# Normed rows through PSUM: which engine adds the input, which the constant row, in a graph layer

### Which function is being tuned?

```python
h = jnp.maximum(_layernorm(x, axis=-1), 0.0)          # x: 100000 x 256 f32
hw = h @ W_in2f
Wij = (ssp(edge_attr @ Wf1 + bf1) @ Wf2 + bf2) * edge_weight   # 25000 edges
m = segment_sum(hw[dst] * Wij, src, num_segments=100000)
m = ssp(m @ Wo1 + bo1) @ Wo2 + bo2                    # ssp(x) = softplus(x) - log 2
return x + (h + m)
```

### Which lines change?

ScalarE writes the normed rows of a part into the two banks of `ps_u` instead of `hs`, a bank at a time, once VectorE has emptied that bank. TensorE adds the constant row on each bank (one bf16 matmul that accumulates). VectorE adds x from SBUF to each bank and writes `hs`. The identity products of x and the two adds of part 3 go away. The orders on the engines change with it: on ScalarE `keep_rows` comes after the first stream part and `copy_proj`, and part 3 after the copies of `h_t`; on TensorE part 3 comes after the projection, part 0 after `filter_2`, part 1 after `turn_edges`; on VectorE the statistics come in halves, the variance ahead of part 2, part 3 in the next quad's turn. `lone_parts` is made with one band instead of two.

```diff
+            def norm_stream(q, b):
+                g = 2 * q + b // 2
+                for k in range(KC):
+                    part = 8 * q + 2 * b + k
+                    if part < KC:
+                        act.wait_ge(lone_opened, 1)
+                    else:
+                        act.wait_ge(part_summed, part - KC + 1)
+                    for i in range(2):
+                        a = (b % 2) * 4 + 2 * k + i
+                        c = (b // 2) * GA + a
+                        ins = act.activation(ps_u[:, k, bass.ts(i, F)], xs[:, g % XS, a], ACT.Relu,
+                                             bias=shift[:, q % 2, c:c + 1], scale=rstd[:, q % 2, c:c + 1])
+                    ins.then_inc(stream_normed, 1)
...
             for q in range(QUADS):
+                norm_edges(q)
+                norm_stream(q, 0)
+                if q:
+                    copy_proj(q - 1)
                 if q >= 2:
                     keep_rows(q - 2)
-                norm_edges(q)
-                norm_stream(q, 0)
-                if q:
-                    copy_proj(q - 1)
                 norm_stream(q, 1)
...
                 act.activation(flat(soft[:, :, :]), flat(soft[:, :, :]), ACT.Ln, bias=1.0).then_inc(log_done, 1)
-                norm_stream(q, 3)
...
                 if q + 1 < QUADS:
                     seed(q + 1)
+                norm_stream(q, 3)
...
+            def add_lone(q, b):
+                for k in range(KC):
+                    pe.wait_ge(stream_normed, 8 * q + 2 * b + k + 1)
+                    pe.matmul(ps_u[:, k], all_ones[:, :], flat(lone_parts[:, :, :]), start=False, stop=True,
+                              skip_group_check=True).then_inc(lone_added, 1)
...
             for q in range(QUADS):
                 if q:
                     project(q - 1)
-                copy_x(q, 0)
-                if q:
+                    add_lone(q - 1, 3)
                     turn_row(q - 1)
                     filter_2(q - 1)
+                add_lone(q, 0)
                 filter_1(q)
-                copy_x(q, 1)
                 turn_edges(q)
+                add_lone(q, 1)
                 if q:
                     merge(q - 1)
-                copy_x(q, 2)
+                add_lone(q, 2)
...
+            def combine(q, b):
+                g = 2 * q + b // 2
+                if b % 2 == 0 and g >= HS:
+                    dve.wait_ge(out_stored[g % HS], 16 * (g // HS))
+                for k in range(KC):
+                    a = (b % 2) * 4 + 2 * k
+                    dve.wait_ge(lone_added, 8 * q + 2 * b + k + 1)
+                    dve.tensor_tensor(flat(hs[:, g % HS, a:a + 2]), ps_u[:, k], flat(xs[:, g % XS, a:a + 2]), ALU.add
+                                      ).then_inc(part_summed, 1)
...
             for q in range(QUADS):
                 more = q + 1 < QUADS
+                if q:
+                    combine(q - 1, 3)
                 if more:
-                    stream_stats(q + 1, 0)
+                    stream_stats(q + 1, 0, 0)
+                if q:
+                    find_equal(q - 1)
+                if more:
+                    stream_stats(q + 1, 0, 1)
                 combine(q, 0)
-                if q:
-                    find_equal(q - 1)
                 if more:
                     edge_stats(q + 1)
                 if q:
                     message(q - 1)
                     find_rows(q - 1)
                 combine(q, 1)
+                if more:
+                    stream_stats(q + 1, 1, 0)
 
                 dve.wait_ge(exp_done, q + 1)
                 dve.tensor_scalar(flat(soft[:, :, :]), flat(soft[:, :, :]), EXP_CAP, None, ALU.min).then_inc(capped, 1)
                 if more:
-                    stream_stats(q + 1, 1)
+                    stream_stats(q + 1, 1, 1)
                     variance_terms(q + 1)
+                    variance_square(q + 1)
+                    variance(q + 1)
+                combine(q, 2)
```

More of the change, by code:

```diff
@@ L36 @@
 EXP_CAP = 2.0 ** 60
-TENSOR_HALVES = (0, 1, 2)
 BAND = 32
@@ L205, in build @@
         stream_normed = sem("stream_normed")
-        x_copied = sem("x_copied")
-        x_added = sem("x_added")
-        half_summed = sem("half_summed")
+        lone_opened = sem("lone_opened")
+        lone_added = sem("lone_added")
+        part_summed = sem("part_summed")
         filt1_done = sem("filt1_done")
@@ L247, in group_rows @@
             return dram[base:base + GR, :].rearrange("(p a) f -> p a f", a=GA)
[L249 to L256, removed]
         @block.sync
@@ L305, in _ @@
                     g = 2 * q + h
-                    sp.wait_ge(half_summed, 4 * q + 2 * h + 2)
+                    sp.wait_ge(part_summed, 4 * (g + 1))
                     if g == 1:
@@ L465, in _ @@
             for q in range(QUADS):
-                if q >= 2:
-                    keep_rows(q - 2)
                 norm_edges(q)
@@ L471, in _ @@
                     copy_proj(q - 1)
+                if q >= 2:
+                    keep_rows(q - 2)
                 norm_stream(q, 1)
@@ L580, in _ @@
                 pe.wait_ge(weights_in[n], 16)
[L582 to L595, removed]
+            for k in range(KC):
+                ins = pe.matmul(ps_u[:, k], all_ones[:, :], flat(lone_parts[:, :, :]), start=True, stop=True)
+            ins.then_inc(lone_opened, 1)
+            def add_lone(q, b):
[3 more added lines that the diff above has]
+                              skip_group_check=True).then_inc(lone_added, 1)
             def project(q):
@@ L661, in _ @@
                     project(q - 1)
-                copy_x(q, 0)
-                if q:
+                    add_lone(q - 1, 3)
                     turn_row(q - 1)
                     filter_2(q - 1)
+                add_lone(q, 0)
                 filter_1(q)
-                copy_x(q, 1)
                 turn_edges(q)
+                add_lone(q, 1)
                 if q:
                     merge(q - 1)
-                copy_x(q, 2)
+                add_lone(q, 2)
             project(QUADS - 1)
+            add_lone(QUADS - 1, 3)
             turn_row(QUADS - 1)
@@ L739, in _, with stream_stats @@
             dve.wait_ge(key_step, 2)
-            def stream_stats(q, h):
+            def stream_stats(q, h, half):
                 g = 2 * q + h
                 dve.wait_ge(x_loaded[g % XS], 16 * (g // XS + 1))
-                for a in range(GA):
+                for a in range(half * 4, half * 4 + 4):
                     ins = dve.bn_stats(stats[:, q % 2, h * GA + a], xs[:, g % XS, a])
-                if h == 1:
+                if h == 1 and half == 1:
                     ins.then_inc(stats_made, 1)
@@ L818, in _ @@
             dve.tensor_tensor(filt_row[:, :], ps_f[:, 1, 0:F], bf2_row[:, :], ALU.add).then_inc(setup_done, 1)
-            stream_stats(0, 0)
             edge_stats(0)
-            stream_stats(0, 1)
+            for h in range(2):
+                for half in range(2):
+                    stream_stats(0, h, half)
             variance_terms(0)
@@ L838, in _ @@
             dve.wait_ge(setup_done, 3)
-            for n, (row, parts) in enumerate(((lone_row, lone_parts), (filt_row, filt_parts))):
+            for n, (row, parts, pick) in enumerate(((lone_row, lone_parts, ident), (filt_row, filt_parts, picks))):
                 dve.wait_ge(lone_step, 6 * n)
@@ L843, in _ @@
                 dve.tensor_tensor(lone_rest[:, :], row[:, :], lone_hi[:, :], ALU.subtract)
-                dve.tensor_scalar(lone_sum[:, :], lone_hi[:, :], picks[:, 0:1], None, ALU.mult).then_inc(lone_step, 1)
+                dve.tensor_scalar(lone_sum[:, :], lone_hi[:, :], pick[:, 0:1], None, ALU.mult).then_inc(lone_step, 1)
                 dve.wait_ge(lone_step, 6 * n + 2)
@@ L849, in _ @@
                 dve.wait_ge(lone_step, 6 * n + 4)
-                dve.scalar_tensor_tensor(out=lone_rest[:, :], in0=lone_mid[:, :], scalar=picks[:, 1:2],
+                dve.scalar_tensor_tensor(out=lone_rest[:, :], in0=lone_mid[:, :], scalar=pick[:, 1:2],
                                          in1=lone_sum[:, :], op0=ALU.mult, op1=ALU.add).then_inc(lone_step, 1)
@@ L853, in _ @@
                 for a in range(2):
-                    ins = dve.scalar_tensor_tensor(out=parts[:, a], in0=lone_low[:, :], scalar=picks[:, 2:3],
+                    ins = dve.scalar_tensor_tensor(out=parts[:, a], in0=lone_low[:, :], scalar=pick[:, 2:3],
                                                    in1=lone_rest[:, :], op0=ALU.mult, op1=ALU.add)
@@ L911, in message @@
                                   ALU.mult).then_inc(msg_ready, 1)
[L913 to L927, removed]
+            def combine(q, b):
+                g = 2 * q + b // 2
+                if b % 2 == 0 and g >= HS:
+                    dve.wait_ge(out_stored[g % HS], 16 * (g // HS))
+                for k in range(KC):
+                    a = (b % 2) * 4 + 2 * k
+                    dve.wait_ge(lone_added, 8 * q + 2 * b + k + 1)
```

(18 more changed lines are left out.)

### What does the profiler show before the change?

One profiled execution on the slowest core, in us unless ns is written; L12 is line 12 of the kernel. 1 busy time (PEld: TensorE's weight loads), 2 busy tenths in 40 slices (PEclk: granted clock), 3 DMA queues, 4 the chain that ended last, 5 costly groups with the idle time before them and its releaser, 6 DMA issues.

```text
span 1521.9 us, 20192 instructions
## 1 busy us (share of the span) xinstructions
PE 1423.4 (94%) x6107; PEld 914.1 (60%) x6107; DVE 1188.3 (78%) x3281; ACT 950.3 (62%) x1865; POOL 1050.9 (69%) x804
## 2 busy tenths in 40 slices
PE   7788999999999999999999999999679999999994
PEld 2225666666666666666666666666447766666663
DVE  8998999999999999999999999998325554454452
ACT  0005888888888878888888888888424444443331
POOL 5002677777777777777777777776528878888886
PEclk9989999999999999999999999999879999999997
DMA  9994899989998989899899998997547877777775
GB/s 312 341 308 148 267 272 278 281 275 276 270 277 271 271 276 277 271 276 278 271 275 278 281 276 269 279 272 227 108 117 137 137 131 140 140 139 139 140 110 58
DMA packets 143788, 348.09 MB, mean 229 GB/s; under 512 B 20960, under 2 KB 105920, under 8 KB 118592
## 3 DMA queue, kind: packets, MB, share of 16 engines
q1 hardware_dynamic: 71552, 268.78, 52.8%
q0 software_dynamic: 72128, 78.02, 30.7%
HBM read 163.21 MB, written 183.53 MB: 228 GB/s over the span
## 4 chain that ended last, share of the span: by engine, by line
PE 41%; POOL 18%; DVE 15%; issue 11%; ACT 9%; DMA 5%; SPq 0%; DVEq 0%; POOLq 0%; ACTq 0%
POOL out_rows L404 17%; PE ps_u L590 11%; PE ps_h L602 11%; PE ps_f L622 10%; ACT hs L441 6%; DVE hs L920 4%; DMA xs<-in_x 4%; PE ps_a L634 3%; DVE high_hot L799 3%; ACT h_t L490 3%; DVE low_hot L798 2%; PE ps_u L593 2%; DVE soft L944 2%; PE ps_a L610 2%; DVE stats L745 1%
## 5 line engine op out<-in xcount | busy, mean ns | idle before, releaser
L377 POOL DMA_INDIRECT segment_sums<-row_now,add_idx x196 | 318.7, 1626 | 154.8 <-DMA segment_sums<-row_now,add_idx 75.5
L441 ACT ACTIVATE hs<-xs,shift,rstd 128x256 f32<-128x256 f32 x784 | 404.5, 590 | 0.0
L404 POOL DMA_INDIRECT out_rows<-xg,out_idx x196 | 315.6, 1610 | 92.1 <-issue 64.2
L367 POOL DMA_INDIRECT look_now<-slot_table,look_idx x196 | 216.1, 1102 | 155.4 <-DMA slot_table<-slots_i 96.0
L590 PE MATMUL ps_u<-xs,ident 128*128 128x512 f32 x588 | 281.5, 601 | 2.2 <-DVE hs L920 2.2
L745 DVE BATCH_NORM_STATS2 stats<-xs 128x6 f32<-128x256 f32 x784 | 265.0, 411 | 7.2 <-DMA xs<-in_x 7.1
L359 POOL DMA_INDIRECT xg<-in_x,dst_i x196 | 194.6, 993 | 59.6 <-issue 56.2
L920 DVE TENSOR_TENSOR hs<-hs,ps_u 128x1024 f32<-128x1024 f32 x147 | 179.0, 1218 | 56.7 <-PE ps_u L593 42.5
L602 PE MATMUL ps_h<-w_in_s,h_t 128*128 128x256 f32 x784 | 183.9, 388 | 19.9 <-ACT h_t L490 19.9
L991 DVE TENSOR_SCALAR xs<-xs 128x1024 f32<-128x1024 f32 x49 | 36.2, 739 | 189.8 <-ACT xs L512 189.8
L622 PE MATMUL ps_f<-wf_s,soft 128*128 128x256 f32 x784 | 182.3, 386 | 0.0
(11 more groups left out here) (131 smaller groups left out, 2137.6 us busy)
## 6 DMA issues: line engine op xcount, KB each, us to landing
xs<-in_x SPq DMA_DIRECT2D x98, 1024.0 KB, 7.8
out_rows<-hs SPq DMA_DIRECT2D x98, 1024.0 KB, 5.1
segment_sums<-zeros SPq DMA_DIRECT2D x5, 5280.0 KB, 38.7
row_now<-segment_sums SPq DMA_DIRECT2D x49, 528.0 KB, 3.9
attr<-in_attr_t SPq DMA_DIRECT2D x49, 128.0 KB, 8.8
xg<-in_x,dst_i POOLq DMA_INDIRECT x196, 3.3
look_now<-slot_table,look_idx POOLq DMA_INDIRECT x196
segment_sums<-row_now,add_idx POOLq DMA_INDIRECT x196
```

The source lines that it names most:

```text
L367: pool.indirect_dma_start(look_now[:, q % 4, j:j + 1], None, table[:, :], at(look_idx[:, c:c + 1])).then_inc(looked[q % 4], 16)
L377: pool.indirect_dma_start(sums[:, :], at(add_idx[:, q % RN, j:j + 1]), row_now[:, q % RN, j], None, compute_op=ALU.add).then_inc(added, 16)
L404: pool.indirect_dma_start(out[:, :], at(out_idx[:, q % 4, j:j + 1]), f_out_rows[:, q % 4, j], None, compute_op=ALU.add).then_inc(out_added ...
L441: ins = act.activation(hs[:, g % HS, a], xs[:, g % XS, a], ACT.Relu, bias=shift[:, q % 2, c:c + 1], scale=rstd[:, q % 2, c:c + 1])
```

### What were the times without the change?

| | |
|---|---|
| median of 3 runs | 1524.78 us (1524.62 to 1526.06) |
| profiled execution, own time / span | 1523.66 / 1521.9 us |
| busy PE / DVE / ACT / POOL, whole span | 94% / 78% / 62% / 69% |
| the same in 130 to 1065 us of 935 us | 913.69 / 866.31 / 764.53 / 686.36 us |
| DMA share there | 0.90 |
| x copy by identity, L590 | x588, mean 601 ns |
| constant row to PSUM, L593 | x122 in 400 us, mean 385 ns |
| add of a part from PSUM, L920 (128x1024) | x147, mean 1218 ns |
| norm of a stream row block, L441 (128x256) | x784, mean 590 ns |
| message product, L910 (128x1024) | mean 1209 ns |
| stream statistics, L745 (128x256) | x784, 265.0 us busy |

### Did it help?

Slower: a run takes 18.7% more time than it did.

The changed kernel took 1811.19 us (median of 4 runs, 1809.56 to 1812.54), the kernel before in the same comparison 1525.42 us: ratio 1.187, 95% interval 1.1851 to 1.1893. It is 286 us slower.

The account below looks back on a forecast made before the run. A new ring of waits, not TensorE's work, was to bound the kernel: 4.1 to 5.2 us more per quad over 48 quads gave about 1750 us; half of 80 us for the lower clock made it 1790, range 1690 to 1900.

Parts of the forecast that it names:

- A ring of waits decides: Across ScalarE, TensorE and VectorE: late keep_rows holds up filter_2, adding in all 4.1 to 5.2 us per quad.
- filter_2 starts 3.2 to 4.3 us later: On TensorE: filter_2's block, before about 6.3 us after the projection's start, now begins after 9.5 or about 10.6 us.
- the main sum of 9.5 us: Projection 3.72, constant row about 0.4, first bank's add about 0.7, then ScalarE 2.06, 1.54 and 1.06, before filter_2.
- the case where the edge norms are late: On ScalarE: edge norms of 2.1 us come late, so filter_2 begins about 10.6 us after the projection's start.
- 0.9 us more from filter_2's end to the next projection: Mostly VectorE's work behind add_lone(q, 0), with logarithm, copies and constant row: 10.2 us where it was 9.3.
- The lower clock: TensorE's 8.5 us on the ring grow at granted clock 0.83; 80 us over 48 quads, half of that taken.
- The full term, 1.7 us: Growth per quad of TensorE's 8.5 us on the ring before halving; 80 us more over 48 quads.
- The sum: 4.1 to 5.2 us per quad, 200 to 250 us over 48 quads, about 1750; with half the clock's 80, 1790.
- The strongest way to the other side: ScalarE finishes keep_rows early, filter_2 doesn't wait, VectorE's work bounds: about 1475 us; faster by over 0.2% had chance 0.07.
- the forecast's 18.5: VectorE's own work per quad, about 18.5 us, said to bound the kernel if filter_2 doesn't wait.

### Why was the prediction right, and where its terms were off?

The main cause of the 286 us is the order on ScalarE: keep_rows, which reads the merged rows out of `ps_f`, was moved behind the first stream part and the projection's copy, and filter_2 on TensorE may not begin before it. With that one order put back the changed kernel took 1540.38 us instead of 1811.19 (271 us back); with that one order changed the kernel before took 1804.12 instead of 1523.93 us. Of the 286 us, about 180 are filter_2's later start in each quad, and about 106 the lower clock at which TensorE then runs it. The Trainium skill, page "PSUM — Partial Sum Buffer", section "Engine vs sequencer instructions", says that ScalarE's queue is strict first in, first out; the trace agrees: the copy (627.14) and keep_rows (628.56) follow the first part (625.17) in program order, though the merge on TensorE whose rows keep_rows reads had ended at 617.3.

The forecast was 1790 us (1690 to 1900) and slower; measured 1811.19. Point by point:

- **A ring of waits decides, not the work of an engine.** Right. In the stretch 130 to 1065 us VectorE was busy 639.80 us, ScalarE 594.43 and TensorE 631.53 of 935, where it had been 866.31, 764.53 and 913.69; each is busy for a smaller share, and the kernel is slower. (The stretch holds fewer quads now; over the whole longer stage, 130 to 1370 us, VectorE and ScalarE were busy 839.94 and 786.67 us, nearly what they were.)
- **filter_2 starts 3.2 to 4.3 us later.** Right in size: 9.71 us after the projection's start instead of 6.33, so 3.4 us more. The way to it was named second: the main sum of 9.5 us went through the projection, the constant row and the first bank's add. That step failed. The last part's first bank came free in time, if only by about 0.5 us (its add began at 623.96, one bank's add takes 0.68, and ScalarE began to write at 625.17), and ScalarE came to the first part from the edge norms (623.19 to 625.27), which wait for VectorE's last norm step; the forecast had that only as the case where the edge norms are late, at 10.6 us.
- **0.9 us more from filter_2's end to the next projection.** Too much: 9.67 us (635.35 to 645.02) instead of 9.31, so 0.4 us.
- **The lower clock, 0.8 us per quad after halving (40 us).** Mis-sized, and the largest error. filter_2 with its constant row took 5.67 us in the quad read, against 3.97 before, and the mean over all quads is higher: its two lines took 307.2 us in 49 quads, 6.3 per quad, against 201.3 and 4.1 before. That is 106 us, 2.2 per quad. With TensorE kept busy by repeated transposes in the wait, the kernel took 1726.44 us, 85 us less, and the two lines 88 us less. The full term, 1.7 us, would have been 80 us; there was no reason in the rows to halve it. It was also put in the wrong place: the loss is nearly all in filter_2, at a granted clock of 0.50 to 0.69 (1.2 GHz in part or throughout) after an idle time of 5.1 us, while the projection hardly changed (191.9 us against 183.9).
- **The sum.** In the quad read, 3.4 + 1.7 + 0.4 = 5.5 us; its turn is 25.04 us against 19.61. Turns of 26.17 us, which alternate with it, differ only in filter_2's products (6.25 us instead of 5.13). Over all quads the turn is 25.65 against 19.63 (the kernel before by the same reading, 140.3 to 1082.7), and 48 times 6.0 us is 289 us, the 286 measured. That the forecast came within 21 us is in part luck, since two errors of opposite sign met: without the clock it had 200 to 250 us where about 180 were measured, and for the clock 40 where 106 were.
- **The strongest way to the other side, 1475 us if filter_2 doesn't wait.** The condition was made true by putting keep_rows first again, and the time was 1540.38 us. What the price left out is the lower clock of the projection, which lies on the ring in that kernel: it took 5.41 us instead of 3.72 in 41 of 49 quads and 6.76 in the first. In the six turns behind a projection of 3.72 us the turn was 18.5 to 18.7 us, near the forecast's 18.5; in the others it was 20.2 to 20.8 (the first left out). So the size was right for the turns without the lower clock. The reason was not: VectorE's own work does not bound even there, since it still waits 0.8 us per turn for the last part's constant row, which stands behind the projection, and 2.5 us in the long ones.

On the clock, the Trainium skill, page "TensorE: Matmul & The Clock Gate", section "HAM oscillation — how this bites in real kernels", says that work in bursts between waits can begin each burst at the lower clock, and that keeping TensorE supplied avoids it. The trace agrees: filter_2's products took 5.13 and 6.25 us in two quads after the wait, and 3.72 us in 38 of 49 quads with the wait filled. The same page's section "Part 1: The HAM clock gate (the "warmup" mystery)" calls the penalty of the ramp less than 1% of a typical kernel's span. That sentence is about the first matmuls of a kernel; here the ramp comes back in every quad, and filling the wait alone gave back 85 of 1811 us, 4.7%.

### What carries over to other kernels?

Before moving a copy-out on one engine, ask which engine waits for the buffer it frees, and follow that wait once around: an off-path read of 1.1 us became, three blocks later in its queue, the gate of a 4 us block on TensorE. The largest wait in a profile need not be the one to remove: ScalarE's 398 us for the adds followed from a 239 us wait on another engine, and only the chain of waits shows which comes first. When a change makes TensorE wait in bursts, add to the wait what the lower clock costs the block after it, in full, if that block is on the ring. What it costs can often be read without another run: sort the turns of one trace by the length of that block, as the turns of 18.5 and 20.2 us were.

### What did the runs show of the hardware that was not expected?

- Idle time alone does not tell the clock. The projection waited 2.10 us in the changed kernel and ran at a granted clock of 1.00 (3.72 us), and with keep_rows first it took about 5.4 us in 41 of 49 quads after waits of 2.1 to 2.4 us, yet 3.72 us in six others after the same 2.10 us. No run took apart what makes the difference.
- Useless work paid: 28 extra transposes per quad on TensorE, in a wait, made the kernel 85 us faster.
- ScalarE's normed rows, 128 x 256, took 553 ns on average into PSUM against 590 ns into SBUF; the edges' rows of the same shape, still written to SBUF, took 589 ns in the changed kernel. The Trainium skill, page "ScalarE: Activation LUTs", section "Step-by-step: what each stage is for", says that ScalarE is faster into PSUM than into SBUF; the trace agrees.
